# Attention's head outputs written four columns further on, and the projection added in one piece of 512 columns

## What was changed

ACT and POOL write each half in three pieces: seven windows wholly, four columns further on, and the eighth window in two pieces of four columns, one at the right edge of the row and one, wrapped, at the left. So the bank comes out in the order of the unshifted row, and DVE adds it in one instruction.

```diff
+            def rolled_pieces(image, windows):
+
+                rows, win = rows_view(image), window_order(windows)
+                most = rows[:, :, SHIFT:SHIFT + WS * (NW - 1)].rearrange("p i (w j) -> p w i j", j=WS)
+                return [(most, win[:, 0:NW - 1, :, :]),
+                        (rows[:, :, W - SHIFT:W], win[:, NW - 1, :, 0:SHIFT]),
+                        (rows[:, :, 0:SHIFT], win[:, NW - 1, :, SHIFT:WS])]
...
                     for g in range(CT):
                         pool.wait_ge(o_hi_set, CT * r + g + 1)
-                        G.tensor_tensor(image_order(ot_lo[:, g, :]), window_order(ot[:, g, :]), image_order(ot_hi[:, g, :]),
-                                        ALU.subtract).then_inc(o_lo_set, 1)
+                        for (low, src), (high, _) in zip(rolled_pieces(ot_lo[:, g, :], ot[:, g, :]),
+                                                         rolled_pieces(ot_hi[:, g, :], ot[:, g, :])):
+                            last = G.tensor_tensor(low, src, high, ALU.subtract)
+                        last.then_inc(o_lo_set, 1)
...
                     for g in range(CT):
-                        S.activation(image_order(ot_hi[:, g, :]), window_order(ot[:, g, :]), ACT.Copy).then_inc(o_hi_set, 1)
+                        for dst, src in rolled_pieces(ot_hi[:, g, :], ot[:, g, :]):
+                            last = S.activation(dst, src, ACT.Copy)
+                        last.then_inc(o_hi_set, 1)
...
-                    img, out_rows = rows_view(xr[:, r % 3, co, :]), rows_view(bank(FILL[f"p{co}.{r}"]))
-                    for to, at_, n in ((SHIFT, 0, W - SHIFT), (0, W - SHIFT, SHIFT)):
-                        last = V.scalar_tensor_tensor(img[:, :, to:to + n], out_rows[:, :, at_:at_ + n], out_scale,
-                                                      img[:, :, to:to + n], ALU.mult, ALU.add)
-                    last.then_inc(qp_taken, 1)
+                    row = xr[:, r % 3, co, :]
+                    V.scalar_tensor_tensor(row, bank(FILL[f"p{co}.{r}"]), out_scale, row, ALU.mult, ALU.add
+                                           ).then_inc(qp_taken, 1)
```

## The computation

```python
xs = jnp.roll(x, (-shift, -shift), axis=(2, 3))          # shift = 4, windows of 8x8
xw = xs.reshape(B, C, nH, ws, nW, ws).transpose(0, 2, 4, 3, 5, 1).reshape(B, nWin, N, C)
...                                                      # qkv, scores, softmax
out = jnp.einsum('bwhnm,bwhmd->bwhnd', attn, v)
out = out.transpose(0, 1, 3, 2, 4).reshape(B, nWin, N, C)
out = out @ w_o + b_o
out = out.reshape(B, nH, nW, ws, ws, C).transpose(0, 5, 1, 3, 2, 4).reshape(B, C, H, W)
return jnp.roll(out, (shift, shift), axis=(2, 3))        # x = x + this
```

## The kernel as it stood

| | |
|---|---|
| median of three runs | 2878.24 us |
| profiled execution | 2871.03 us, its span 2869.2 us |
| busy, share of the span | TensorE 83%, DVE 80%, ACT 58%, POOL 48% |
| 2460 to 2500 us (front of the last image beside attention) | TensorE 35.4, DVE 37.8, ACT 29.3, POOL 15.1 us of 40 |
| 2540 to 2580 us (its convolutions beside attention) | TensorE 40.0, DVE 25.7, ACT 26.1, POOL 28.0 us of 40 |
| 2740 to 2800 us (last rows, attention alone) | TensorE 51.6, DVE 39.7, ACT 42.5, POOL 33.2 us of 60 |

### Profiler output for the unedited kernel

The page is one execution under the profiler, slowest core; times in us unless marked ns, Lnnn a source line. Parts: engine busy times, 40 slices in busy tenths (PEclk is TensorE's granted clock), DMA queues, the critical chain, the costliest instruction groups (busy, mean ns, idle before and its releaser), DMA issues. The chain is left out here.

```text
span 2869.2 us, 68252 instructions
## 1 busy us (share of the span) xinstructions
PE 2368.1 (83%) x27252; PEld 1337.8 (47%) x27252; DVE 2303.8 (80%) x4579; ACT 1654.8 (58%) x4200; POOL 1390.7 (48%) x1132
## 2 busy tenths in 40 slices
PE   0376828899798988899798988899798988899788
PEld 0232315444554545444554545444454545444555
DVE  7877866879888797979878797979878797978665
ACT  0322137754866568664866558664866558664665
POOL 2413561355724564355724565354824565354454
PEclk9968968999899989999899999999999999999999
DMA  5400310015010241004110241004110141001111
GB/s 147 121 1 16 122 42 24 31 38 170 16 46 23 82 133 31 31 31 148 45 46 24 76 139 32 31 31 139 55 46 24 62 145 39 31 30 45 61 52 47
DMA packets 90337, 176.13 MB, mean 61 GB/s; under 512 B 37526, under 2 KB 50470, under 8 KB 80422
## 3 DMA queue, kind: packets, MB, share of 16 engines
q1 hardware_dynamic: 90022, 171.77, 18.2%
HBM read 98.86 MB, written 72.86 MB: 60 GB/s over the span
## 5 line engine op out<-in xcount | busy, mean ns | idle before, releaser
L2021 PE MATMUL F<-g_raw,cw_hi 128*128 128x512 f16 x2304 | 700.0, 386 | 28.1 <-DVE ytj L1454 10.9
L879 POOL TENSOR_TENSOR xs<-xs,rec 128x512 f32<-128x512 f32 x256 | 282.0, 1102 | 731.4 <-DVE rec L1796 728.5
L1158 ACT ACTIVATE xs<-xs,mx 128x64 f32<-128x64 f32 x1792 | 447.4, 336 | 131.4 <-DVE mx L1791 131.4
L2021 PE MATMUL F<-g_raw,cw_lo 128*128 128x512 f16 x1152 | 443.6, 385 | 0.0
L2021 PEld LDWEIGHTS F<-g_raw,cw_hi 128*128 128x128 f16 x2304 | 222.6, 99 | 296.4 <-issue 19.6
L1780 DVE TENSOR_TENSOR xs<-SP,bias 128x512 f32<-128x512 f32 (+2 forms) x384 | 181.8, 501 | 120.2 <-PE SP L2112 118.8
L864 POOL TENSOR_TENSOR tmp<-X,uw 128x512 f32<-128x512 f32 x128 | 171.5, 1351 | 179.1 <-DVE X L1636 114.3
L1795 DVE TENSOR_REDUCE sums<-xs 128x8 f32<-128x512 f32 x256 | 172.9, 675 | 95.1 <-ACT xs L1158 69.2
L2080 PE MATMUL QP<-tok_hi,qkv_hi 128*128 128x512 f16 x470 | 182.8, 389 | 51.9 <-ACT qq L1139 28.9
L1369 DVE SCALAR_TENSOR_TENSOR g_raw<-l0c,gn,g_raw 128x512 f16<-128x512 f32 x192 | 171.2, 934 | 50.0 <-ACT g_raw L1016 35.2
L2140 PE MATMUL O<-prt,vv 64*32 64x64 f32 x8192 | 175.0, 228 | 32.1 <-ACT prt L1165 28.3
(11 more groups left out here) (322 smaller groups left out, 5786.7 us busy)
## 6 DMA issues: line engine op xcount, KB each, us to landing
scratch_x<-X SPq DMA_DIRECT2D x32, 1024.0 KB, 7.4
xs<-scratch_x SPq DMA_DIRECT2D x56, 512.0 KB, 3.6
out_x<-xs SPq DMA_DIRECT2D x56, 512.0 KB, 2.8
X<-in_x SPq DMA_DIRECT2D x25, 1024.0 KB, 5.5
l0c<-scratch_t SPq DMA_DIRECT2D x8, 1876.0 KB, 9.7
l0c<-in_x SPq DMA_DIRECT2D x7, 1024.0 KB, 5.6
l0c<-scratch_t SPq DMA_DIRECT2D x8, 640.0 KB, 12.3
l0c<-scratch_t SPq DMA_DIRECT2D x8, 576.0 KB, 13.9
```

The costliest lines, as they stand in the source:

```text
L879: G.tensor_tensor(keyed(sc[:, u % 4, :]), keyed(sc[:, u % 4, :]), rec[:, u % 4, :].unsqueeze(2).to_broadcast([P, 8, TOK]), ALU.mult).then_ ...
L1158: last = S.activation(keys, keys, ACT.Exp, bias=mx[:, u % 4, i:i + 1])
L2021: last = T.matmul(F[:, n % 2, :], wgt[:, ci, C3 * comp + dx, P * co:P * co + P], win[which], start=(ci == 0 and dx == 0 and j == 0), stop= ...
```

## A guess before measuring

DVE beside image fronts, TensorE beside convolutions and, in the last rows, the way from head outputs to projection were taken to bound the kernel; 8 - 1 + 9 - 7 + 3 = 12 us more gave 2890 us, between 2876 and 2903 us.

## Timing with the edit

New time over old: 1.0083, so slower.

The changed kernel took 2902.78 us, the median of four runs (2900.34 to 2906.08 us), against 2879.03 us for the kernel before in the same comparison. The ratio is 1.0083, with a 95% interval from 1.0068 to 1.0099: slower by 24 us. The profiled executions took 2903.23 and 2871.03 us, 32 us apart; single executions of the kernel before reached from 2863 to 2886 us over the study, and the profiled one is among its quicker ones. So sizes are taken from the ratios and places from the traces.

A forecast was written before the change was run, and what follows sets the result against it.

The forecast's parts named there:

- Starts on POOL: Two added starts per low half on POOL: 1.16 us become about 1.56 us; POOL gets 51 us more in all.
- Starts on ACT: Two added starts per high half on ACT, about 0.25 us each: 0.62 us become about 1.07 us; 58 us in all.
- all five pairs of low halves: Last rows' chain of waits: 1.25 us more in each of five rows with a pair, 0.85 us in two with single pieces.
- DVE's gain: DVE's shorter additions give back 1 us in the last rows and 7 us in seven images, half where DVE is full.
- The halves' cost: Longer halves on ACT and POOL add 8 us in the last rows, 9 us at seams, 3 us through later exponentials.
- the last rows: Rows with no other image beside them: the chain from head outputs to projection grows 8 us, DVE gives back 1 us.
- the seams between images: Seven seams each expose the same chain from head outputs to projection once: 7 times 1.25 us, 9 us more.
- ACT's exponentials: In ACT's crowded stretches the exponentials come later, at an estimated cost of 3 us.
- The way to the other side: DVE alone sets the pace, longer halves hidden except in last rows: 15 us off, 7 on, 2870 us; faster by over 0.3%: 0.09.

## Review

### Why the prediction had the direction and half of the size

The main cause of the loss: POOL writes each low half of attention's output in three instructions in place of one, which takes 3.06 us in place of 2.27 for a row's two halves, and TensorE's projection waits for them. With only these pieces put back into one instruction, the ratio to the kernel before fell from 1.0083 to 1.0038, 13 of the 24 us with an uncertainty of about 7 (17 by the medians), and the matmuls' waits for the low half fell from 20.1 to 6.0 us. With only ACT's pieces put back it fell to 1.0075, 2 us with an uncertainty of about 9 (9 by the medians).

- **Direction and range.** Forecast was 2890 us between 2876 and 2903 us, with a chance of 0.56 that it is slower by over 0.3%. Measured were 2902.78 us, slower by 24 us where 12 were forecast. The direction and its reason, POOL's low half on the way to the projection, were right; that the time is still inside the range, by 0.2 us, is luck.
- **Starts on POOL, 0.4 us for each low half.** Right: 0.79 us for two. The 51 us more of POOL's time were 50.
- **Starts on ACT, 0.45 us for each high half.** Wrong by more than half: 0.37 us for two, 0.19 each, and 23 us in all in place of 58. The price of 0.25 us a start came from exponentials of 64 columns with a bias for each piece; for back-to-back copies it is 0.09 us. The sum also put ACT's part before all five pairs of low halves on the chain of waits, where one of the five was released by TensorE.
- **DVE's gain, 1 + 7 us.** Not refuted: with the addition alone in two pieces again the changed kernel went from 1.0083 to 1.0127, 13 us with an uncertainty of about 9, and by the medians 7. Alone, on the kernel before, the single addition took off 5 us (ratio 0.9982, 0.9966 to 0.9997).
- **The halves' cost, 8 + 9 + 3 = 20 us** for the last rows, the seams between images and ACT's exponentials. This is the step that failed by size: with DVE's addition in two pieces the longer halves alone cost 1.27%, 37 us. In the last rows, forecast at 8 - 1 = 7 us, the change alone costs 13 us (1.0045, 1.003 to 1.006). Beside other images, forecast at 9 + 3 - 7 = 5 us, it alone costs 15 us (1.0053, 1.0034 to 1.0073). No run parts the seams from the rest of an image, nor the exponentials.
- **What the sum left out.** First, it lengthened only the pieces that already lay on the chain of waits. POOL's share of that chain went from 13.7 to 25.8 us, not by 12 times 0.4 = 4.8 us: low halves that had just been in time now came late, so that 16 in place of 12 lie on the chain, and three rows' pieces took 3.5 us. Part of that took the place of other waits, for TensorE's idle time in the last rows rose by only 5 us in the means, from 33.5 to 34.2 us in the four traces without POOL's pieces there to 38.5 to 40.3 us in the four with them. Second, it took TensorE's time as fixed. TensorE was busy 22 us longer with the same matmuls, at a granted clock of 0.93 in place of 0.938: in one row of windows the clock fell to 1.2 GHz behind a longer wait, and twelve matmuls took 4.9 us in place of 2.7. Of the 22 us, 11 can be chance: by so much did two traces of the same code differ. Over all traces POOL's pieces go with about 17 us more of TensorE's busy time. How much of the 24 us is the clock was not isolated; no run holds the clock up.
- **ACT's part** is smaller and less certain. In the four traces with its pieces beside other images TensorE is idle there for 274.3 to 278.3 us, in the four without them for 267.7 to 270.9 us, about 7 us more; in the last rows they change next to nothing.
- **The way to the other side**, DVE alone setting the pace beside the images (2870 us), did not come about: the change made only there is 15 us slower.

Open: whether ACT's and POOL's pieces add. On the kernel with DVE's single addition, ACT's alone cost 16 us, POOL's alone 27 us and both 29 us, each uncertain by 6 to 9 us; by TensorE's busy and idle times they may well add.

### What to carry to other kernels

Before splitting an instruction to save one elsewhere, count starts on the slower engine of the path that somebody waits for: here 16 us of busy time came off DVE and 50 went onto POOL, whose output TensorE needs at once. Price not only the pieces on the chain of waits but also those that end just in time, because the same growth brings them onto it. Where TensorE waits longer, look at the granted clock behind the wait: here the same six matmuls took 2.56 us in place of 1.29. Compare also TensorE's whole idle time between kernels: a wait that is put down to a new releaser may only have replaced another. A single trace of each kernel can mislead: here seven images' work took 10 us more in one trace than in another of the same code, where the whole change was 24 us.

### What the runs showed of the hardware

A short ACT copy is cheap when it follows another. Its record is 213 ns for 32 columns, 569 for 448 and 622 for 512, but two more copies in a row lengthened the whole by 0.19 us only, as the records overlap:

```profile
L1190 ACT ACTIVATE ot_hi<-ot 128x448 f16<-128x448 f32 x18 | 10.2, 569 | 0.3
L1190 ACT ACTIVATE ot_hi<-ot 128x32 f16<-128x32 f32 x36 | 6.0, 213 | 0.0
```

(after, 2700 to 2902 us; busy us and mean ns, then idle time before.) The Trainium skill, "VectorE: DVE Perf Modes", in its section on the TRN2 errata, has 224 cycles and one for each column at 1.2 GHz for ScalarE from SBUF to SBUF, which gives an estimate of 213, 560 and 613 ns; the records agree within 2%.

In three of the last rows POOL's six pieces took 3.5 us in place of 3.06. In all three a subtraction of two SBUF operands on DVE fell beside them; it took 0.95 us in two of them, 0.69 us in the third, and 0.68 us in most places. One of the three:

```profile
2857.68 3.51 POOL L904 TENSOR_TENSOR ot_lo<-ot,ot_hi 128x448 f16<-128x448 f32 x6 [1.53 <-ACT ot_hi L1190]
```

```profile
2859.92 0.95 DVE L1777 TENSOR_TENSOR tok_lo<-tok,tok_hi 128x512 f16<-128x512 f32 x1 [0.64 <-ACT tok_hi L1134]
```

So POOL's pieces were longer beside it each time, and the subtraction in two of three. The Trainium skill, "GPSIMD Engine Reference", section 1 (Specifications), says that GpSimd's way to SBUF is shared with VectorE and that VectorE's instructions with two SBUF inputs contend with it; these two lines agree, and no run here tests it by itself.
